# The one-hot operands of a scatter-add by matmul: bf16 in three parts, or fp32 in one

## The edit

The value is no longer split. Row one-hots and column one-hots times value are fp32, one matrix each, and a step is two fp32 matmuls. VectorE makes every value matrix, and the row one-hots of six of the sixteen steps; ScalarE makes the other ten row one-hots, each as relu(1 - (iota - row)^2) in two dependent operations through a scratch buffer of its own. It no longer waits for VectorE's comparison. The numbers of dummy matmuls are smaller, and the preparation of the edges has 6 operations in place of 11.

```diff
--- before.py
+++ after.py
@@ -126,6 +126,7 @@
         onesrow = sb("onesrow", [1, P])
         epsc = sb("epsc", [P, 1])
         half_c = sb("half_c", [P, 1])
+        one_c = sb("one_c", [P, 1])
         rev = sb("rev", [P, TG, E])
         wv = sb("wv", [P, D])
         wvb = sb("wvb", [P, D])
@@ -241,15 +242,14 @@
         ident2 = ar.take((2, P))
         b_keep = ar.at
         ev = ar.take((EC,))
-        erf, ecf, evh, evm, evl, evt = [ar.take((EC,)) for _ in range(6)]
-        evb = ar.take((EC,), BF16)
-        iota = ar.take((SEQ,), BF16)
+        erf, ecf, evt, nerf = [ar.take((EC,)) for _ in range(4)]
+        iota = ar.take((SEQ,))
         iotai = Arena(ar.at).take((SEQ,), I32)
-        ER = ar.take((DEEP, SEQ), BF16)
-        EK = ar.take((DEEP, SEQ), BF16)
+        ER = ar.take((DEEP, SEQ))
         edge_ids = Arena(ar.at)
         er, ecl = edge_ids.take((EC,), I32), edge_ids.take((EC,), I32)
-        EV = ar.take((DEEP, 3, SEQ), BF16)
+        EV = ar.take((DEEP, SEQ))
+        apart = [ar.take((SEQ,)) for _ in range(2)]
         zrow = ar.take((SEQ,), BF16)
         xq = ar.take((TG, D))
         ed_end = ar.at
@@ -1423,19 +1423,28 @@
             for u in range(2):
                 pe.matmul(H[:, u, 0:SEQ], zrow[:, 0:P], zrow, start=True, stop=False)
 
-        LULL = {1: 4, 2: 4, 8: 10, 10: 6}
+        LULL = {1: 2, 2: 2, 8: 6, 10: 4}
+        TAKEN = (0, 2, 4, 6, 7, 8, 10, 12, 13, 14)
+
+        def ones_made(g, j):
+
+            return g * len(TAKEN) + sum(k <= j for k in TAKEN)
+
+        def vector_made(g, j):
+
+            return 2 * (EG * g + j + 1) - ones_made(g, j)
 
         def edges_pe(pe, g, lo, hi):
             for j in range(lo, hi):
                 q = j % DEEP
-                for _ in range(LULL.get(j, 1)):
+                for _ in range(LULL.get(j, 0)):
                     pe.matmul(H[:, j % 2, 0:SEQ], zrow[:, 0:P], zrow, start=False, stop=False)
-                pe.wait_ge(S["ed_v"], 3 * EG * g + 3 * (j + 1))
-                pe.wait_ge(S["ed_a"], 2 * EG * g + 2 * (j + 1))
+                pe.wait_ge(S["ed_v"], vector_made(g, j))
+                if ones_made(g, j):
+                    pe.wait_ge(S["ed_a"], ones_made(g, j))
                 for u in range(2):
-                    for k in range(3):
-                        mm = pe.matmul(H[:, u, 0:SEQ], ER[:, q, u * P:(u + 1) * P], EV[:, q, k, :],
-                                       start=False, stop=False)
+                    mm = pe.matmul(H[:, u, 0:SEQ], ER[:, q, u * P:(u + 1) * P], EV[:, q, :],
+                                   start=False, stop=False)
                 mm.then_inc(S["ed_mm"], 1)
 
         def edges_close_pe(pe):
@@ -1691,16 +1700,11 @@
 
             dve.wait_ge(S["edge_ld"], 48)
             ch.step(dve.tensor_copy(erf, er))
-            ch.step(dve.tensor_copy(ecf, ecl))
-            ch.link(dve.tensor_copy(evb, ev))
-            ch.step(dve.tensor_scalar(evt, ecf, 0.0, float(SEQ), ALU.is_lt, ALU.mult))
-            ch.link(dve.tensor_copy(evh, evb))
-            ch.step(dve.tensor_tensor(ecf, ecf, evt, ALU.add))
-            ch.link(dve.tensor_tensor(evl, ev, evh, ALU.subtract))
-            ch.step(dve.tensor_scalar(ecf, ecf, 0.0, float(SEQ - 1), ALU.max, ALU.min))
-            ch.link(dve.tensor_copy(evb, evl))
-            ch.link(dve.tensor_copy(evm, evb))
-            ch.link(dve.tensor_tensor(evl, evl, evm, ALU.subtract))
+            ch.link(dve.tensor_copy(ecf, ecl))
+            ch.step(dve.tensor_scalar(nerf, erf, -1.0, None, ALU.mult))
+            ch.link(dve.tensor_scalar(evt, ecf, 0.0, float(SEQ), ALU.is_lt, ALU.mult))
+            ch.link(dve.tensor_tensor(ecf, ecf, evt, ALU.add))
+            ch.link(dve.tensor_scalar(ecf, ecf, 0.0, float(SEQ - 1), ALU.max, ALU.min))
             dve.nop().then_inc(S["ed_prep"], 1)
 
         def edges_dve(dve, g, lo, hi):
@@ -1709,21 +1713,26 @@
                 q = j % DEEP
                 dve.wait_ge(S["ed_mm"], EG * g + j + 1)
                 col = EG * g + j
-                dve.tensor_scalar(EK[:, q, :], iota, ecf[:, bass.ds(col, 1)], None,
-                                  ALU.is_equal).then_inc(S["ed_v"], 1)
-                dve.tensor_scalar(ER[:, q, :], iota, erf[:, bass.ds(col, 1)], None,
-                                  ALU.is_equal).then_inc(S["ed_v"], 1)
-                dve.tensor_scalar(EV[:, q, 0, :], iota, ecf[:, bass.ds(col, 1)], evh[:, bass.ds(col, 1)],
+                if j not in TAKEN:
+                    dve.tensor_scalar(ER[:, q, :], iota, erf[:, bass.ds(col, 1)], None,
+                                      ALU.is_equal).then_inc(S["ed_v"], 1)
+                dve.tensor_scalar(EV[:, q, :], iota, ecf[:, bass.ds(col, 1)], ev[:, bass.ds(col, 1)],
                                   ALU.is_equal, ALU.mult).then_inc(S["ed_v"], 1)
 
         def edges_act(act, g, lo, hi):
 
             for j in range(lo, hi):
-                q = j % DEEP
-                hold(act, S["ed_v"], 3 * EG * g + 3 * j + 1)
-                for k, v in ((1, evm), (2, evl)):
-                    act.activation(EV[:, q, k, :], EK[:, q, :], ACT.Copy,
-                                   scale=v[:, bass.ds(EG * g + j, 1)]).then_inc(S["ed_a"], 1)
+                if j not in TAKEN:
+                    continue
+                q, n = j % DEEP, ones_made(g, j)
+                if n > 2:
+                    act.wait_ge(S["ed_a"], n - 2)
+                act.activation(apart[n % 2], iota, ACT.Square,
+                               bias=nerf[:, bass.ds(EG * g + j, 1)]).then_inc(S["ed_sq"], 1)
+                act.wait_ge(S["ed_mm"], EG * g + j + 1)
+                act.wait_ge(S["ed_sq"], n)
+                act.activation(ER[:, q, :], apart[n % 2], ACT.Relu, bias=one_c[:, 0:1],
+                               scale=-1.0).then_inc(S["ed_a"], 1)
 
         def b_dve(dve):
             ch = Chain(dve, S["b_ch"], 0)
@@ -2501,6 +2510,7 @@
             ch.step(pool.memset(epsc[:, :], LN_EPS))
             ch.step(pool.memset(idle[:, :], 0.0))
             ch.step(pool.memset(half_c[:, :], 0.5))
+            ch.step(pool.memset(one_c[:, :], 1.0))
             ch.step(pool.memset(avg, 1.0 / LSEG))
             ch.step(pool.memset(blk, 1.0))
             ch.step(pool.memset(hmask, 0.0))
```

## What the kernel has to compute

```python
data = scores[0]
contrib = adj_vals * data[adj_rows, adj_cols]
A_raw = jax.ops.segment_sum(contrib, adj_rows, num_segments=n)   # n = 256
```

## The kernel as it stood

| what | value |
|---|---|
| time, median of 3 | 2487.36 us |
| profiled execution, span | 2493.4 us |
| busy over the span: PE, DVE, ACT, POOL | 82%, 57%, 50%, 26% |
| edge matmuls (L1437), whole kernel | x768, 299 ns mean |
| ScalarE's edge operations (L1725) | x256, 495 ns mean |
| one group, from the layer norm statistics at 136.16 us to those at 165.11 us | 28.95 us |
| granted TensorE clock, 62-124, 124-187, 187-249 us | 0.90, 0.89, 0.86 |

### Its profile

One profiled execution on the slowest core, in us unless ns is written; L12 is line 12 of the kernel. 1 busy time (PEld: TensorE's weight loads), 2 busy tenths in 40 slices (PEclk: granted clock), 3 DMA queues, 4 the chain that ended last, 5 costly groups with the idle time before them and its releaser, 6 DMA issues.

```text
span 2493.4 us, 39494 instructions
## 1 busy us (share of the span) xinstructions
PE 2034.5 (82%) x13898; PEld 1600.0 (64%) x13898; DVE 1425.7 (57%) x4130; ACT 1235.5 (50%) x2670; POOL 648.7 (26%) x663
## 2 busy tenths in 40 slices
PE   2777772587878788998899889989988999788884
PEld 2666551476657556875787578657866876665764
DVE  5887626453556665565656665656575356346522
ACT  3776413443446456555545554555455546345421
POOL 3111003232221132233223332332233224022052
PEclk9988975798999899999999999999999999889997
DMA  7100000112121211322132213212222312312121
GB/s 240 43 1 1 2 1 1 31 52 66 57 56 33 70 49 55 89 58 64 40 91 61 65 42 84 70 53 62 66 70 61 89 50 64 89 31 59 41 63 47
DMA packets 228950, 141.33 MB, mean 57 GB/s; under 512 B 116489, under 2 KB 206732, under 8 KB 228754
## 3 DMA queue, kind: packets, MB, share of 16 engines
q1 hardware_dynamic: 174320, 85.60, 13.6%
q0 software_dynamic: 16960, 34.74, 4.6%
q10 hardware_dynamic: 37474, 18.46, 2.6%
HBM read 82.48 MB, written 57.16 MB: 56 GB/s over the span
## 4 chain that ended last, share of the span: by engine, by line
PE 50%; DVE 24%; ACT 11%; issue 6%; DMA 4%; POOL 2%; SPq 2%; ACTq 0%; POOLq 0%; DVEq 0%
PE PS L908 16%; PE PS L876 8%; DVE AR L1085 3%; PE PS L1207 3%; PE PS L1170 3%; PE PS L1188 3%; PE PS L1193 2%; ACT AR L1141 2%; DVE small L332 2%; PE PS L1437 2%; ACT AR L362 2%; ACT AR L837 2%; DVE xnT L1269 1%; PE PS L911 1%; DVE AR L795 1%
## 5 line engine op out<-in xcount | busy, mean ns | idle before, releaser
L908 PE MATMUL PS<-AR,W 128*128 128x256 f32 x2560 | 641.2, 398 | 21.6 <-DVE AR L795 15.6
L795 DVE TENSOR_TENSOR AR<-AR,PS 128x512 f32<-128x512 f32 (+1 forms) x384 | 228.3, 596 | 642.5 <-ACT AR L837 513.8
L908 PEld LDWEIGHTS PS<-AR,W 128*128 128x128 f32 x2560 | 489.5, 200 | 90.3 <-issue 17.0
L837 ACT ACTIVATE AR<-PS 128x512 f32<-128x512 f32 (+1 forms) x384 | 201.0, 525 | 545.0 <-PE PS L908 427.6
L1085 DVE TENSOR_REDUCE AR<-PS 128x2 f32<-128x512 f32 x512 | 336.8, 687 | 158.7 <-PE PS L1170 154.4
L1141 ACT ACTIVATE AR<-PS 128x512 f32<-128x512 f32 x512 | 303.7, 600 | 233.5 <-PE PS L1193 229.0
L876 PE MATMUL PS<-AR,WO 128*128 128x256 f32 (+1 forms) x1536 | 356.9, 382 | 0.0
L876 PEld LDWEIGHTS PS<-AR,WO 128*128 128x128 f32 (+1 forms) x1536 | 295.0, 193 | 42.5
L1170 PE MATMUL PS<-AR 128*128 128x256 bf16 x1024 | 204.5, 287 | 41.4 <-DVE AR L1085 25.2
L743 POOL DMA_INDIRECT AR<-YE,gidx1c x128 | 129.1, 1009 | 381.7 <-issue 280.9
L743 POOL DMA_INDIRECT AR<-YE,gidx x128 | 128.4, 1003 | 346.8 <-ACT AR L1141 307.1
(11 more groups left out here) (361 smaller groups left out, 2850.0 us busy)
## 6 DMA issues: line engine op xcount, KB each, us to landing
AR<-XE SPq DMA_DIRECT2D x128, 128.0 KB
YE<-AR ACTq DMA_DIRECT2D x128, 128.0 KB
AR<-QD SPq DMA_DIRECT2D x384, 32.0 KB
QD<-AR SPq DMA_DIRECT2D x8, 768.0 KB, 5.4
AR<-KD SPq DMA_DIRECT2D x64, 96.0 KB
W<-in_L_ffn_w_kernel_dram SPq DMA_DIRECT2D x2, 2560.0 KB, 13.2
OD<-AR SPq DMA_DIRECT2D x128, 36.0 KB
X<-in_L_attn_dense_dram SPq DMA_DIRECT2D x8, 512.0 KB, 4.3
```

The source lines that it names most:

```text
L795: ins = dve.tensor_tensor(hf[:, cols], gl[i % 2][:, cols], H[:, 2 * (i % 2) + 1, cols], ALU.mult)
L837: ins = act.activation(gl[i % 2][:, cols], H[:, 2 * (i % 2), cols], ACT.Gelu_apprx_tanh)
L908: mm = pe.matmul(H[:, b0, b * CAP:(b + 1) * CAP], w0[:, e, hb * P:(hb + 1) * P], xeT[e % 2], start=True, stop=True)
```

## On the chip

The edit hardly moved the run time (-0.34%).

With 20 runs of each, the changed kernel takes 2489.98 us (median, 2470.86 to 2495.72) and the kernel before 2498.05 us (2485.48 to 2502.71). The ratio is 0.9966 with a 95% interval of 0.9954 to 0.9979: faster by 0.34%, 8.5 us (8.1 us by the two medians). The profiled executions took 2493.4 us before and 2484.7 us after, 8.7 us less.

The account below looks back on a forecast made before the run. The first stage was taken as bound by a chain from VectorE to ScalarE to TensorE and back, no engine full. VectorE's 15 us back, matmuls' 15 us more, then about 4, 2 and 3 us gained: about 9 us less, 2478 us, range 2458 to 2497.

Parts of the forecast that it names:

- The sum: Whole kernel, through the edge stage only: about 9 us less, 2478 us, later stages untouched.
- The chances: Whole kernel: faster by over 0.5% 0.38, within 0.5% 0.46, slower by over 0.5% 0.16.
- The prices: Edge stage, per step: six bf16 matmuls 0.66 us, two fp32 0.89; VectorE fp32 operation 0.33; ScalarE pair 0.95.
- The terms on the chain: Chain 50 to 450 us: VectorE's edge lines, 52 us, give 15 us back; edge matmuls, 46 us, take 15 us.
- Waiting for ScalarE in the late steps: Late steps of the edge stage: some waiting for ScalarE goes, about 3 us.
- The preparation of the edges: Edge stage: shorter preparation of the values gives about 2 us.
- The dummies: Edge stage: dummy matmuls hold 1.7% of the chain, 6.8 us, of which about 4 us go.
- The strongest way to a slower kernel: Group ends: fp32 lengthens TensorE's backlog 1.5 us, clock stays lower; about 12 us lost, 2500 us; slower by over 0.5% 0.16.

## Afterwards

### Why the prediction was wrong in its terms, though near in its sum

**The measured outcome and its main cause.** The kernel became 0.34% faster, 8.5 us, and the edge stage, the eight groups in which the one-hots are made and multiplied, ends 8.2 us earlier. The largest part that was measured by itself is VectorE's lighter edge work: with one of its three operations per step left out of the old kernel, and the rest unchanged, the stage ended 5.9 us earlier. The second is the removal of 22 dummy matmuls a group: with them put back under fp32, the stage ended 4.6 us later. That second part came only together with the fp32 matmuls: the same dummies taken out of the bf16 kernel made its stage 5.9 us longer, as the granted clock fell from 0.89 to 0.83.

These two are more than the 8.2 us, so something costs about 2 us. What fp32 matmuls and ScalarE's pairs cost each wasn't measured by itself. But the sharing with ScalarE costs: with all row one-hots on VectorE the stage was 6.6 us shorter still, though VectorE then works only 7.7 us less than before the change. How the gain divides between less work on VectorE and less work on ScalarE is therefore open. The old kernel without ScalarE's edge work ended its stage 1.3 us later, but at a clock of 0.85 in place of 0.89, and with the lower clock taken off its landmark products it would be some 6 us earlier, by an estimate. Each stage's end comes from one trace, and in whole time only the changed kernel and its three variants (old dummies, all row one-hots on VectorE, narrower wait) are clear of the kernel before.

**Why not more.** Up to the end of the stage VectorE was freed of 25 us and ScalarE of 29 us. The saving ran into a wait of VectorE for ScalarE's normalized rows, 0 us before and 6.1 us after; with that wait narrowed to the rows it needs, 3.1 us more came out. And a row one-hot on ScalarE is two dependent operations, 1.01 us: of TensorE's waits ahead of the edge matmuls, 38.1 us after 46.3 us, ScalarE now ends 38.0 us, where it had ended 16.2 us.

**The sum.** The terms added up to a gain of about 9 us, and 8.2 us came in the stage. The figure of 2478 us was 12 us too low, though inside its range of 2458 to 2497. It was counted from a median of three runs, and with 20 runs the kernel before stood 10.7 us higher, so that 2478 us stood for a gain of 20 us where 8.5 us were measured. The chances put "within 0.5%" first, which 0.34% is.

**The prices** were right. The two fp32 matmuls of a step were put at 0.89 us and took 0.90 us in a row of six steps; VectorE's fp32 operations were put at 0.33 us and took 0.32 us with the product and 0.26 us without; ScalarE's pair was put at 0.95 us and took 1.01 us. The 0.66 us for six bf16 matmuls is what they hold of the chain; the row cited for it has 0.82 us, fill and drain included.

**The terms on the chain** were the step that failed. The prediction took the chain of waits between 50 and 450 us (what each step was released by, followed back from the end) and scaled the shares in it: VectorE's edge lines, 52 us, would shrink by 30% and give 15 us, and the edge matmuls, 46 us, would grow by a third and take 15 us. Instead VectorE's value operations, the only edge line of VectorE that is still in the list, fell to 2.7% of 400 us, 11 us, and the edge matmuls didn't grow but fell to 9.4%, 38 us. ScalarE's normalized rows, which the sum put at nothing, came in with 10.4%, 42 us. Shares of a chain were scaled in proportion, but a chain moves to another engine when its links get shorter. That the sum came out near the measured gain is luck: it had neither the large fall of both edge terms nor the new links on ScalarE that nearly made up for it.

**Waiting for ScalarE in the late steps** was to shrink, worth 3 us. Instead VectorE got a new wait there, for ScalarE's rows, of 6.1 us in all.

**The preparation of the edges** was to give 2 us and gave nothing: VectorE's first statistics wait for the input's DMA either way, and start at 25.79 us before and 25.73 us after.

**The dummies** were to give about 4 us, and under fp32 they gave 4.6 us. The strongest way to a slower kernel, a longer backlog of fp32 matmuls with fewer dummies leaving the clock lower, didn't happen: the clock rose from 0.89 to 0.94. For bf16 it was the right fear: the bf16 kernel with fewer dummies has a clock of 0.83 and a stage 5.9 us longer.

### What to carry to other kernels

Dummy matmuls (products with a row of zeros) and the length of the useful ones are one setting: tune the dummies again whenever the operands' type, or an engine's pace ahead of TensorE, is changed, and read the granted clock of the stretch beside the time. When work is taken off an engine in a ring of semaphores, look for the next wait it will meet, among them a shared counter that makes it wait for rows it doesn't read. Before moving an operation to a less busy engine compare the latency there, two dependent operations of 1.01 us against one of 0.26 us here, and not the busy shares.

### What the runs showed of the hardware that was not expected

Less work didn't make the stage shorter, twice: with 22 bf16 dummies a group fewer it took 5.9 us more, and without ScalarE's edge work 1.3 us more. Both kernels had matmuls on the chain at the lower clock level: 3.04 us in place of 1.78 us for an fp32 product in the first, 3.23 us in place of 1.71 us for the landmark product in five groups of the second.

A VectorE operation that meets the last microsecond of GpSimd's conversion of 1024 elements is held until it ends. Timeline of the changed kernel:

```profile
173.09 3.62 POOL L446 TENSOR_SCALAR xnT<-tmp 128x1024 bf16<-128x1024 f32 x1 [24.46 <-DVE tmp L417]
...
175.15 0.41 DVE L1719 TENSOR_SCALAR AR<-AR 128x256 f32<-128x256 f32 x1
175.47 0.35 DVE L1717 TENSOR_SCALAR AR<-AR 128x256 f32<-128x256 f32 x1
...
175.73 1.13 DVE L1719 TENSOR_SCALAR AR<-AR 128x256 f32<-128x256 f32 x1
```

GpSimd ends at 176.71 us, and the third VectorE operation, which takes 0.41 us elsewhere, at 176.86 us; the kernel before does the same with bf16 operands (1.05 us in place of 0.28 us for a comparison that starts 0.97 us before GpSimd's end). The Trainium skill, "SBUF — State Buffer", section "SBUF: two separate sides", says that VectorE and GpSimd share one pair of ports under an exclusive lock, held for a whole instruction, which VectorE takes in some of its modes. The trace agrees in that the third operation ends 0.15 us after GpSimd's. It differs in that the two ahead of it, of the same kinds, passed at their usual length while GpSimd's was running, so a lock over GpSimd's whole instruction isn't what was measured here. No run here took GpSimd's conversion away, so the cause isn't shown.
